# Moving a transpose, three one-hots and the passes of the last layers in a recommendation tower

## What was changed

The turn of the first gathered chunk of the first tile moves from beside the first group to beside the fourth, and the look-ups that stood at groups 2 to 4 move to groups 1 to 3. Three one-hots of the first tile, row block 5 of the first and third chunk and row block 4 of the second, are made by ScalarE instead of VectorE. TensorE multiplies zeros, 16 times before its first look-up and 6 times before the second chunk. In the last tile the passes of the layers stand in pairs at two of five groups, and a pair is always of one sum; the last quarter of the first layer (`LAST_QUARTER`) is summed in `aux_ps` beside the groups, and the first three are the ones that are summed in two parts.

```diff
+ZEROS_FIRST, ZEROS_BETWEEN = 16, 6
...
-    plan.append(("hid1", TILES - 1, 0, (Z_BLOCKS - 1, None)))
+    plan.append(("hid1", TILES - 1, LAST_QUARTER, (Z_BLOCKS - 1, None)))
...
-LOOK_UPS = {(1, 0): (1, (3, 3, 2)), (1, 1): (4, (3, 3, 2)), (1, 2): (8, (3, 3, 2, 2)),
+LOOK_UPS = {(1, 0): (0, (3, 3, 2)), (1, 1): (4, (3, 3, 2)), (1, 2): (8, (3, 3, 2, 2)),
...
-FIRST_TURN_AT = {0: (0, 3), 7: (0, 4), 12: (0, 5), 19: (0, 6), 26: (0, 7), 33: (0, 8), 40: (0, 9)}
+FIRST_TURN_AT = {3: (0, 3), 7: (0, 4), 12: (0, 5), 19: (0, 6), 26: (0, 7), 33: (0, 8), 40: (0, 9)}
...
+EARLY_ON_ACT = [((0, 5),), ((1, 4),), ((2, 5),)]
...
 def on_act(n, c, k):
+    if n == 0:
+        return any((c, k) in some for some in EARLY_ON_ACT)
...
-LAST_BESIDE = {40: [("hid1", TILES - 1, 0, (PART, None))],
-               42: [("hid1", TILES - 1, 0, (PART + 1, 0))], 43: [("hid1", TILES - 1, 0, (PART + 1, 1))]}
+LAST_QUARTER = HID1 // P - 1
+TWO_IN_FIVE = 2
...
-    for m in range(HID1 // P):
+    for m in range(LAST_QUARTER):
         for t in range(PART):
             yield "part", TILES - 1, m, t, False
+    for t in range(Z_BLOCKS - 1):
+        yield "hid1", TILES - 1, LAST_QUARTER, t, t > 0
...
+def spread_passes():
+    left = list(passes())
+    since_halves = since_two = 0
+    for n in range(1, TILES):
+        behind = []
+        for _ in later_tile(n):
+            if behind:
+                yield behind.pop()
+                continue
+            if not left:
+                yield []
+                continue
+            kind, tile, m, t, can_split = left.pop(0)
+            halves = can_split and (tile == TILES - 1 if n == TILES - 1 else since_halves >= WHOLE_PASSES)
+            if halves:
+                behind = [[(kind, tile, m, (t, 1))]]
+                since_halves = 0
+                yield [(kind, tile, m, (t, 0))]
+                continue
+            since_halves += 1
+            here = whole_pass(kind, tile, m, t)
+            if n == TILES - 1:
+                since_two += TWO_IN_FIVE
+                if since_two >= 5 and left[0][:3] == (kind, tile, m) and (tile < TILES - 1 or kind == "part"):
+                    here += whole_pass(*left.pop(0)[:4])
+                    since_two -= 5
+            yield here
...
+            act.wait_ge(first_loaded[0], 16)
+            early_matrices(0)
...
                 elif kind == "hot":
                     act.wait_ge(onehot_used, HOT_STEP[n, c, k] + 1)
                     nc.scalar.activation(et(n, c), aux_ps[:, :], ACT.Copy).then_inc(aux_taken, 1)
+                    if n == 0 and c + 1 < len(EARLY_ON_ACT):
+                        early_matrices(c + 1)
...
+            def multiply_zeros(many):
+                for _ in range(many):
+                    nc.tensor.matmul(t_ps[T_SLOTS - 1][:, 1, :], zeros[:, 0:P], zeros, start=True, stop=True)
...
+                if (n, c, k) == (0, 1, 0):
+                    multiply_zeros(ZEROS_BETWEEN)
...
+            pe.wait_ge(zeros_made, 1)
+            multiply_zeros(ZEROS_FIRST)
...
-            for m in range(1, HID1 // P):
+            for m in range(LAST_QUARTER):
                 for t in range(PART, Z_BLOCKS - 1):
                     last_hid1(m, t)
-            layer("hid1", TILES - 1, 0, Z_BLOCKS - 1, None)
-            for m in range(1, HID1 // P):
+            layer("hid1", TILES - 1, LAST_QUARTER, Z_BLOCKS - 1, None)
+            for m in range(LAST_QUARTER):
                 last_hid1(m, Z_BLOCKS - 1).then_inc(aux_filled, 1)
-            for t in range(HID1 // P):
+            pe.wait_ge(aux_taken, len(JOBS))
+            for m in range(HID2 // P):
+                last_hid2(m, LAST_QUARTER)
+            for t in range(LAST_QUARTER):
```

More of the change, by code:

```diff
@@ L200, in passes, with whole_pass @@
         yield "out", n, 0, 0, False
-    for m in range(HID1 // P):
+    for m in range(LAST_QUARTER):
         for t in range(PART):
             yield "part", TILES - 1, m, t, False
[L206 to L218, removed]
+    for t in range(Z_BLOCKS - 1):
+        yield "hid1", TILES - 1, LAST_QUARTER, t, t > 0
+def whole_pass(kind, n, m, t):
+    return [(kind, n, m, (x, None)) for x in range(HID2 // P)] if kind == "out" else [(kind, n, m, (t, None))]
+def spread_passes():
[25 more added lines that the diff above has]
+            yield here
 def beside_later_tiles():
-    left = passes()
-    spread, together = spread_passes(left, True), spread_passes(left, False)
+    layers = spread_passes()
     for n in range(1, TILES):
@@ L229, in beside_later_tiles @@
         for k, _ in enumerate(later_tile(n)):
[L230 to L235, removed]
+            yield next(layers) + ([("block", *turns[k], 0)] if k in turns else [])
 PLAN, GROUPS = work()
@@ L251 @@
 JOB = {job: x for x, job in enumerate(JOBS)}
-TAKEN_BY_ACT = len(JOBS) - 1
 BLOCK_TURN = {(n, c): x for x, (n, c) in enumerate((n, c) for kind, n, c, _ in PLAN if kind == "block")}
@@ L410, in dlrm_tower_kernel @@
         gathered = [sem(f"gathered{r}") for r in range(ROW_SLOTS)]
+        zeros_made = sem("zeros_made")
         rest_made = sem("rest_made")
@@ L429, in dlrm_tower_kernel @@
         GATHERS = 16 * PER * BT
+        zeros = prod[:, 0, 0, :].bitcast(BF16)[:, 0:TB]
         def et(n, c):
@@ L513, in _ @@
             for n in range(TILES):
-                sp.wait_ge(aux_taken, (JOB["out", n, 0] if n < TILES - 1 else TAKEN_BY_ACT + HID2 // P) + 1)
+                sp.wait_ge(aux_taken, (JOB["out", n, 0] if n < TILES - 1 else len(JOBS) + HID2 // P) + 1)
                 sp.dma_start(out_v[n], y[0:P:DIM, :]).then_inc(y_stored, 16)
@@ L567, in compare @@
                     act.wait_ge(ids16_loaded[u % IDS_SLOTS], 16 * (u // IDS_SLOTS + 1))
-                    act.wait_ge(onehot_used, j - ONEHOT_SLOTS + 1)
+                    if j >= ONEHOT_SLOTS:
+                        act.wait_ge(onehot_used, j - ONEHOT_SLOTS + 1)
                 to = onehot[:, j % ONEHOT_SLOTS, fields, :]
@@ L573, in compare, with early_matrices @@
                 nc.scalar.activation(to, to, ACT.Relu, bias=1.0, scale=-1.0).then_inc(onehot_made_act, 1)
+            def early_matrices(part):
+                for c, k in EARLY_ON_ACT[part]:
+                    for half in range(2):
+                        compare(HOT_STEP[0, c, k], half)
             def take_z(n, b, g):
@@ L587, in _ @@
                     for half in range(2):
-                        if j - half < len(HOT_STEPS) and ON_ACT[j - half]:
+                        if j - half < len(HOT_STEPS) and ON_ACT[j - half] and HOT_STEPS[j - half][0] > 0:
                             compare(j - half, half)
@@ L592, in _ @@
                         take_z(*Z_LAST[n], n)
-                elif kind in ("t", "block") or not ends_job(kind, n, c, k) or (kind, n) == ("hid1", TILES - 1):
+                elif kind in ("t", "block") or not ends_job(kind, n, c, k):
                     continue
@@ L620, in _ @@
                     nc.scalar.activation(y[:, :], aux_ps[:, 0:TB // PER], ACT.Copy).then_inc(aux_taken, 1)
-            fills = len(FILLS) + HID1 // P - 1
+            fills = len(FILLS) + LAST_QUARTER
             for m in range(HID2 // P):
@@ L678, in find_rows @@
                                         ALU.add).then_inc(rows_known, 1)
+            nc.vector.memset(zeros, 0.0).then_inc(zeros_made, 1)
             split(FIRST[0], 0, first_loaded[0])
@@ L701, in _ @@
                     block_turn(n, c)
-            for m in range(HID1 // P):
-                dve.wait_ge(aux_filled, len(FILLS) + m)
+            for m in range(LAST_QUARTER):
+                dve.wait_ge(aux_filled, len(FILLS) + m + 1)
                 if m == 0:
-                    dve.wait_ge(aux_taken, TAKEN_BY_ACT)
-                second = aux_ps[:, :] if m == 0 else last_bank(m)
-                nc.vector.tensor_tensor(h1[:, m, :], second, h1[:, m, :], ALU.add).then_inc(h1_summed, 1)
+                    dve.wait_ge(aux_taken, JOB["part", TILES - 1, LAST_QUARTER - 1] + 1)
+                nc.vector.tensor_tensor(h1[:, m, :], last_bank(m), h1[:, m, :], ALU.add).then_inc(h1_summed, 1)
                 dve.wait_ge(h1_summed, m + 1)
@@ L795, in hid1 @@
                 rows_b = batch_rows(half)
-                first_t = PART if n == TILES - 1 and last_t == Z_BLOCKS - 1 else 0
                 for q in range(PER):
@@ L799, in hid1 @@
                     last = nc.tensor.matmul(aux_ps[q * DIM:(q + 1) * DIM, rows_b], w1[:, t, at],
-                                            z_place(n, t)[:, rows_b], start=(t == first_t), stop=(t == last_t),
+                                            z_place(n, t)[:, rows_b], start=(t == 0), stop=(t == last_t),
                                             tile_position=(0, q * DIM))
@@ L817, in last_hid2 @@
                 return nc.tensor.matmul(last_bank(HID1 // P + m), w2[:, t, m * P:(m + 1) * P], h1[:, t, :],
-                                        start=(t == 0), stop=(t == HID1 // P - 1))
```

(10 more changed lines are left out.)

## What the kernel has to compute

```python
e = stack([tbl_f[ids[:, f]] for f in range(40)], axis=1)          # (2048, 40, 32)
z = einsum('bke,kef,bkf->bk', e[:, I], W, e[:, J])                # 780 pairs, W (780, 32, 32)
h = concatenate([z, dense_ctx], axis=1)                           # (2048, 796)
h = maximum(h @ W_top1 + b_top1, 0)                               # 512
h = maximum(h @ W_top2 + b_top2, 0)                               # 256
y = h @ W_top3                                                    # 1
```

## Where the time went without the edit

| what | before |
|---|---|
| time, median of 3 | 642.83 us (642.36 to 643.36) |
| the profiled execution: its time, its span | 643.11 us, 641.3 us |
| TensorE busy | 619.7 us, 97% of the span |
| VectorE, GpSimd, ScalarE busy | 83%, 67%, 22% |
| granted clock of TensorE, mean; from 26 to 29 us | 0.997; 0.50 |
| TensorE idle ahead of the look-ups of the second and the third chunk | 1.79 us, 2.84 us |
| 24 look-up matmuls at a granted clock of 1.00 | 1.29 us |
| a one-hot half on ScalarE | 1.14 us and 1.06 us |
| waits of TensorE for ScalarE between 34 us and the end | 2.4, 1.0, 0.8, 0.7, 0.7, 0.4, 0.4 us |
| gathers issued by GpSimd | 448, the last at 575.2 us |

### Profiler output for the unedited kernel

The page is one execution under the profiler, slowest core; times in us unless marked ns, Lnnn a source line. Parts: engine busy times, 40 slices in busy tenths (PEclk is TensorE's granted clock), DMA queues, the critical chain, the costliest instruction groups (busy, mean ns, idle before and its releaser), DMA issues.

```text
span 641.3 us, 16960 instructions
## 1 busy us (share of the span) xinstructions
PE 619.7 (97%) x7702; PEld 165.5 (26%) x7702; DVE 535.1 (83%) x526; ACT 140.1 (22%) x164; POOL 432.5 (67%) x452
## 2 busy tenths in 40 slices
PE   4799999999999999999999999999999999999998
PEld 2333323323232222222222222222222222211223
DVE  6998999999999888988888888888887777776862
ACT  1066787477730000000100000000000001001001
POOL 4777777777777777777777777777777777770000
PEclk9899999999999999999999999999999999999999
DMA  7931222000014000010000010000110000010000
GB/s 238 317 81 50 46 50 47 14 14 15 15 16 161 15 15 16 14 15 14 15 14 16 15 16 15 14 15 14 16 15 14 15 14 14 17 14 2 2 1 0
DMA packets 24217, 22.70 MB, mean 35 GB/s; under 512 B 8321, under 2 KB 22545, under 8 KB 24017
## 3 DMA queue, kind: packets, MB, share of 16 engines
q0 software_dynamic: 14336, 7.37, 7.8%
q1 hardware_dynamic: 9392, 13.76, 6.9%
q10 hardware_dynamic: 416, 0.49, 0.3%
HBM read 21.58 MB, written 0.01 MB: 34 GB/s over the span
## 4 chain that ended last, share of the span: by engine, by line
PE 93%; ACT 3%; DVE 3%; DMA 1%; issue 1%; ACTq 0%
PE z_ps L773 30%; PE t_ps L752 27%; PE aux_ps L799 14%; PE aux_ps L726 9%; PE t_ps L757 6%; PE aux_ps L808 3%; DVE onehot L648 2%; PE t_ps L813 1%; PE t_ps L817 1%; DMA ids<-in_hot_ids 1%; ACT onehot L570 1%; PE aux_ps L786 1%; ACT onehot L573 1%; DVE rest L636 0%; ACT h L604 0%
## 5 line engine op out<-in xcount | busy, mean ns | idle before, releaser
L549 POOL DMA_INDIRECT rows<-in_tables,row_of x336 | 318.8, 949 | 102.4 <-issue 102.4
L662 DVE TENSOR_TENSOR prod<-t_ps,et_odd 128x1024 f32<-128x1024 f32 x180 | 208.2, 1201 | 51.5 <-PE t_ps L752 43.4
L662 DVE TENSOR_TENSOR prod<-t_ps,et_even 128x1024 f32<-128x1024 f32 x180 | 208.1, 1200 | 27.2 <-PE t_ps L752 23.1
L773 PE MATMUL z_ps<-prod,pick_sb 128*32 128x512 f32 x1560 | 212.7, 604 | 0.0
L536 POOL DMA_INDIRECT rows<-in_tbl,ids_all x112 | 113.4, 1013 | 41.1 <-issue 33.8
L752 PE MATMUL t_ps<-et_hot,w 32*64 32x512 f32 x1408 | 100.0, 613 | 0.7 <-ACT et_even L600 0.7
L773 PEld LDWEIGHTS z_ps<-prod,pick_sb 128*32 128x32 f32 x1560 | 31.5, 108 | 163.2 <-DVE prod L662 100.5
L726 PE MATMUL aux_ps<-onehot,numbers_raw 128*32 128x512 bf16 x392 | 45.4, 395 | 12.7 <-DVE onehot L648 12.7
L799 PE MATMUL aux_ps<-z_even,w 128*32 128x512 f32 (+1 forms) x440 | 55.4, 538 | 0.7 <-ACT z_even L577 0.7
L648 DVE TENSOR_SCALAR onehot<-ids,numbers_raw 128x2048 bf16<-128x2048 int16 (+1 forms) x82 | 55.2, 717 | 0.9 <-DMA ids<-in_hot_ids 0.9
L570 ACT ACTIVATE onehot<-ids,numbers_raw 128x1024 bf16<-128x1024 int16 x44 | 50.1, 1139 | 20.0 <-PE aux_ps L726 18.6
(11 more groups left out here) (46 smaller groups left out, 293.9 us busy)
## 6 DMA issues: line engine op xcount, KB each, us to landing
ids<-in_hot_ids SPq DMA_DIRECT2D x12, 512.0 KB, 6.9
rows<-in_tables,row_of POOLq DMA_INDIRECT x336
rows<-in_tbl,ids_all POOLq DMA_INDIRECT x112
w<-in_w SPq DMA_DIRECT2D x1, 1792.0 KB
w<-in_pairs SPq DMA_DIRECT2D x2, 576.0 KB, 10.7
w<-in_pairs SPq DMA_DIRECT2D x2, 448.0 KB, 9.4
numbers_raw<-in_hot SPq DMA_DIRECT2D x1, 640.0 KB, 9.2
w<-in_pairs SPq DMA_DIRECT2D x2, 320.0 KB, 8.9
```

The lines of the kernel that those rows point to most:

```text
L549: nc.gpsimd.indirect_dma_start(rows[:, q % ROW_SLOTS, b, first:first + DIM], None, x["tables"], bass.IndirectOffsetOnAxis(ap=row_of[:, c - ...
L662: nc.vector.tensor_tensor(prod[:, g % PROD_SLOTS, 2 * half:2 * half + size, :], ps[:, 0:size, :], et(n, right).unsqueeze(1).to_broadcast([ ...
L773: last = nc.tensor.matmul(z_ps[col * DIM:(col + 1) * DIM, :], pick[:, slot, :], prod[:, g % PROD_SLOTS, u, :], start=(g == column[0]), sto ...
```

## A guess before measuring

TensorE, busy 97% of the span, was taken as the bound. Head 2.2, turn minus 0.3, last tile 3.6 and 1.2 sum to 6.7 us, 6 to 6.5 after the gather cap: 636.6 us, likeliest 634.5 to 639.6.

## Measured

Run time went down by 0.76%.

The changed kernel takes 638.18 us (median of 4, 637.72 to 639.08); the kernel before took 642.74 us beside it. The ratio is 0.9924, with a 95% interval of 0.9912 to 0.9936: faster by 4.6 us. The profiled execution took 637.72 us; its span is 635.9 us, 5.4 us less than that of before, so this one pair of executions shows somewhat more than the medians.

A forecast was written before the change was run, and what follows sets the result against it.

The forecast's parts named there:

- Waits between sums: Last tile: pairs of passes of different sums make TensorE wait for ScalarE's copy; pairs of one sum end these 3.6 us.
- Passes that reach the last groups: Last tile: transforms without a pass beside them took 1.51 us for 1.04, waiting for products; 1.2 us more gained.
- The head: Until the third chunk's look-ups end: TensorE starts 1.3 us earlier, a kept clock adds up to 2.8; counted 2.2 us.
- The turn: First tile, moved to fourth group: 1.88 us product wait goes, copy wait 0.7, perhaps 0.5 more, comes; minus 0.3 us.
- The zeros: Head: they fall into TensorE's pauses, cost nothing, and with the shorter pause may keep the clock, up to 2.8 us.
- the pause: Head: TensorE's 2.84 us pause before the clock's fall to 0.50 at 26 to 29 us; shortened, it may keep the clock.
- The cap by the gathers: Last tile's transpose at 538.3 us: GpSimd's unbroken gathers pass earlier gains only up to TensorE's lead, an estimated 2 us.

## Afterwards

### Why the prediction was right, and where its sum was not

The forecast was 636.6 us with a range of 634.5 to 639.6; the measured 638.18 us lies inside, and the change is faster, as forecast. The size was 6.2 us forecast and 4.6 us measured. **The main cause is that in the last tile two passes standing together now always belong to one sum.** With that alone added to the kernel before, it took 638.38 us against 643.29, 4.9 us less; with the first tile's part alone it took 642.81 us against 643.29. In the one pair of traces the whole change is worth 5.4 us: 1.1 us left of the first tile and 4.3 of the last. That the range held is in part luck: one term of the sum was 1 us too small, and two others (the last groups, the first tile) were together some 2 us too large.

- **Waits between sums, forecast 3.6 us.** A pass is one block of a layer's sum, eight matmuls; two passes of different sums had to wait for ScalarE's copy between them. The mechanism was right, the term too small: 4.6 us. It was taken from the list of waits, which counts 0.8 us for each; the stretch in the chain of waits is 1.01 us longer. Behind each of these waits the eight matmuls of a pass take 1.06 or 1.07 us instead of 0.86. I read that as the pipeline of matmuls having run empty, which no run shows by itself. The Trainium skill gives the latency of a single bf16 matmul at the full clock as (398 + N)/2.4 ns ("TensorE: Matmul & The Clock Gate", section "Single matmul latency"), which is 166 ns beyond the streaming of its N columns; the matmuls here are float32, and the trace's 0.2 us is of that size.
- **Passes that reach the last groups, forecast 1.2 us more.** This step failed: they brought nothing. The whole new order of passes gained 4.3 us in the last tile, and the pairs of one sum alone gained 4.6. Four transforms of the last groups waited 1.4 us in all for products in the kernel before, and that is gone. But a half pass now stands right behind the sum of the block that it reads, at 603.94 us, and waits for ScalarE's copy. In the chain of waits of the kernel after:

```profile
602.90 1.04 PE z_ps L815 x8
603.94 0.02 issue
603.96 0.61 ACT z_odd L609
604.57 0.04 issue
604.61 0.64 PE aux_ps L840 x8
```

  That is 0.67 us of waiting and a half pass of 0.64 us for 0.43: 0.9 us. And the passes are spread over the last groups as halves. Beside half a pass TensorE's group takes 2.5 us, and where VectorE has two products (2.4 us) and a transpose (0.7 us) to do in that time, TensorE waits for it: the transform at 589.04 us takes 1.43 us for 1.04, 0.4 us more. From VectorE's timeline and from the chain of waits of the kernel after:

```profile
587.52 0.70 DVE L708 STREAM_TRANSPOSE et_odd<-rows 128x512 f32<-128x512 f32 x1
```

```profile
588.61 0.43 PE aux_ps L840 x8
589.04 1.43 PE t_ps L794 x15
```

  The two together, 1.3 us, pay back nearly all that the bare groups had cost; the rest is in smaller pieces.
- **The head, forecast 2.2 us.** The first products start 2.9 us earlier: 1.45 us through the earlier start of the look-ups, the rest through the clock, which stayed at 1.00 and so at 2.4 GHz where it had been 0.50, 1.2 GHz, for 3.4 us. What failed is that this would last: 1.5 us were left at 179 us and 1.1 us when the last tile began. With the head's part alone (the turn, the one-hots, the zeros) the medians differ by 0.5 us, with an interval that reaches no change. The traces show where it went. The moved turn takes 0.7 us (next point). Three steps of 0.2 us are seen, at 93.3, 156.2 and 176.8 us: there a one-hot on VectorE takes 0.95 us instead of 0.75 beside GpSimd's gathers. From the timelines of the kernel after and, for the same one-hot, of the kernel before:

```profile
92.74 0.94 POOL L562 DMA_INDIRECT rows<-in_tbl,ids_all  x1 [0.30 <-issue]
93.25 0.95 DVE L684 TENSOR_SCALAR onehot<-ids,numbers_raw 128x2048 bf16<-128x2048 int16 x1
93.98 1.02 POOL L562 DMA_INDIRECT rows<-in_tbl,ids_all  x1 [0.30 <-issue]
```

```profile
95.48 0.75 DVE L648 TENSOR_SCALAR onehot<-ids,numbers_raw 128x2048 bf16<-128x2048 int16 x1
95.67 1.37 POOL L536 DMA_INDIRECT rows<-in_tbl,ids_all  x1 [0.30 <-issue]
```

  In the kernel before GpSimd pays (1.37 us for 0.94), in the kernel after VectorE does, since the one-hot now falls 0.51 us behind the start of a gather. The last 0.4 us go between groups 124 and 131. There the new order has halves where the order of before had whole passes, and beside them a transpose on VectorE at 401.27 us: the next transform waits for products as in the last tile. In the chain of waits of the kernel after:

```profile
402.36 0.43 PE aux_ps L840 x8
402.79 1.43 PE t_ps L794 x14
```

  The kernel with the head's part alone keeps the order of before and keeps 1.25 us to the end of its trace; that trace is of the fastest of its ten executions, 641.85 us for a median of 642.81.
- **The turn, forecast to cost 0.3 us** (a wait of 0.9 us for products goes; 0.7 us for ScalarE's copy and 0.5 because ScalarE is busy come). Between the first products and those of group 5 the lead falls from 2.9 to 2.2 us, so it cost 0.7. The 0.7 us for the copy came; of the 0.5 only 0.2 did (the transform behind the copy takes 1.23 us for 1.04). What failed is that the wait for products would go: of its 0.84 us, 0.54 came back two transforms later (37.09 us, 1.58 us for 1.04). What the sum left out is the reason for which the place matters: the gathered rows land at 34.2 us, and with the shorter head a turn beside the first group waits 2.2 us for them. With the turn put back the kernel took 639.34 us instead of 638.18, which the intervals do not separate, but the products of group 5 start 1.1 us later in its trace.
- **The zeros** were credited together with the pause. Without them the clock stayed at 1.00 too, and the kernel took 638.77 us; without the one-hots on ScalarE, but with zeros, it stayed as well, and the kernel took 639.21 us. What either is worth at the end is below what these runs separate.
- **The cap by the gathers, forecast as the reason for 6 to 6.5 us instead of 6.7.** It was not seen at the transpose of the last tile, which waited 0.2 us before and nothing after. GpSimd's whole stream had come 1.6 us forward (last gather of that chunk issued at 534.6 us instead of 536.2), mostly since its gathers took 430.8 us in all instead of 432.2, and the difference lies in those that overlap a one-hot of VectorE. With the passes alone changed, GpSimd's stream had not come forward, and a transpose one tile earlier, at 339.5 us, waited 1.7 us, which cost that kernel part of its gain (3.3 us measured). So the cap is real, but sits at another place, and a change of VectorE's timing moves it.

### What to carry to other kernels

Where several sums share one accumulator bank, place the change of sum where other work of the engine stands between; two instructions of one sum may stand together, two of different sums cost the copy and here 0.2 us more, which the list of waits does not count. Before passes are spread evenly to fill bare groups, look at what the other engines do beside the thinner groups: the wait moves to them. Before a step is moved earlier or the work ahead of it shortened, look up when its data land, not when they were issued. A gain won in the first tenth of a kernel that several engines pace has to be followed to the end, by the starts of the same instruction in both traces, before it is counted.

### What the runs showed of the hardware

Gathers issued by GpSimd and one-hots on VectorE lengthen each other: 70 gathers that overlap a one-hot took 1.07 us in the mean in the kernel before, the other 378 took 0.95; in the kernel after 71 took 1.04 and the others 0.95. Which of the two pays depends on how far behind the start of a gather the one-hot starts. Of the first tile's gathers and the full one-hots (128x2048) from 36 us on, in the eight traces together:

| one-hot starts behind the gather by, us | pairs | one-hot, us | gather, us |
|---|---|---|---|
| 0.00 to 0.03 | 10 | 0.74 to 0.75 | 0.94 to 0.95 |
| 0.13 to 0.25 | 66 | 0.73 to 0.75 | 0.99 to 1.15 |
| 0.28 to 0.40 | 18 | 0.74 to 0.75 | 1.15 to 1.29 |
| 0.45 to 0.49 | 26 | 0.73 to 0.75 | 1.31 to 1.38 |
| 0.48 (one case) | 1 | 0.97 | 0.94 |
| 0.51 to 0.54 | 23 | 0.92 to 0.96 | 0.94 to 0.95 |
| 0.62 to 0.66 | 19 | 0.80 to 0.86 | 0.94 to 0.95 |
| 0.67 to 0.70 | 11 | 0.77 to 0.79 | 0.94 |
| 0.72 to 0.78 | 5 | 0.74 to 0.75 | 0.94 to 0.95 |

Up to 0.49 us the gather is lengthened, from 0.51 to 0.70 us the one-hot is, and by about so much that it ends as if it had started 0.7 us behind the gather's start. I read this as the gather needing something that the one-hot needs too, from about 0.5 to 0.7 us after its start, and who comes to it first makes the other wait. The Trainium skill says of the port pair that both engines share that it is exclusive, held for the full instruction, and that "the loser fully blocks" ("SBUF — State Buffer", section "Terms"). The rows agree in that one of the two is held up and the other not; that a gather holds it for its full 0.94 us is not seen.

The fall of the clock is not the same in every execution. Of the kernel before, 8 of 13 executions had a mean granted clock of 0.997 and 5 had 1.000, with median times of 643.5 and 643.0 us; in an earlier series it was 0.997 in 6 of 7. What a fall costs where it happens is seen from two traces with the same first tile, that of before and that of the kernel with the passes alone changed, whose clock did not fall: the first products start at 34.98 and at 33.86 us, 1.1 us apart. At the end of the kernel that is nearly gone.
